# A blocked attention scan: six sweeps a block instead of eight, the next block's opening moved ahead of the convergence flag, and masks carried as contraction rows

**Trace summary.** How to read it: one execution, slowest core, us unless ns; L and a number is a source line. 1 busy time by engine, 2 the same in 40 slices (tenths; PEclk the granted TensorE clock), 3 DMA queues, 4 the chain that set the end, 5 groups by cost and what they waited for, 6 DMA issues and landing times.

```text
span 2201.5 us, 43763 instructions
## 1 busy us (share of the span) xinstructions
PE 1809.2 (82%) x13421; PEld 1549.8 (70%) x13421; DVE 1169.8 (53%) x3698; ACT 688.2 (31%) x1681; POOL 710.2 (32%) x1039
## 2 busy tenths in 40 slices
PE   5688899999999999999748899999999999992000
PEld 4577788888888888888635787788888787881000
DVE  2244455555555555555578545544555545444665
ACT  3422233333333333333200344333443344340000
POOL 1222233333333333333301412322132213105786
PEclk9878899999999999999968999999999999996555
DMA  5500000000000000000000121212121221105444
GB/s 128 151 2 10 0 10 10 10 10 10 10 10 10 10 10 10 5 5 10 11 10 10 49 67 58 78 49 85 40 78 48 77 87 42 48 27 157 134 124 128
DMA packets 81156, 100.28 MB, mean 46 GB/s; under 512 B 16561, under 2 KB 70578, under 8 KB 80946
## 3 DMA queue, kind: packets, MB, share of 16 engines
q1 hardware_dynamic: 68786, 65.68, 9.5%
q0 software_dynamic: 12288, 33.57, 5.4%
HBM read 65.67 MB, written 33.56 MB: 45 GB/s over the span
## 4 chain that ended last, share of the span: by engine, by line
PE 59%; issue 18%; POOL 10%; DVE 8%; ACT 3%; DMA 1%; ACTq 0%; POOLq 0%; DVEq 0%; SPq 0%
PE bank L477 58%; POOL wbuf L455 5%; POOL shift_mask L381 2%; DVE h_low L1265 2%; POOL rstd L357 2%; ACT h_high L946 1%; DVE stat L1014 1%; ACT Apart L866 1%; DVE w_low L1253 1%; PE bank L768 1%; DVE Asb L1035 1%; ACT arena L830 1%; DVE mv L1016 1%; POOL vare L355 1%; DVE col L1031 1%
## 5 line engine op out<-in xcount | busy, mean ns | idle before, releaser
L477 PE MATMUL bank<-w_both,h_high 128*128 128x512 f32 x1024 | 370.9, 404 | 28.8 <-DVE h_low L1265 16.3
L871 ACT ACTIVATE Ein<-bank,col 128x128 f32<-128x128 f32 x508 | 186.8, 368 | 516.6 <-PE bank L477 470.5
L951 ACT ACTIVATE arena<-bank,b1T 128x512 f32<-128x512 f32 x256 | 176.6, 690 | 548.3 <-PE bank L477 548.3
L1265 DVE TENSOR_TENSOR h_low<-arena,h_high 128x512 fp32r<-128x512 f32 x256 | 200.8, 796 | 232.9 <-ACT h_high L946 232.9
L430 POOL DMA_INDIRECT stage<-x_rows,slot_token x128 | 137.7, 1076 | 517.4 <-PE bank L768 386.7
L477 PE MATMUL bank<-w_both,h_low 128*128 128x256 f32 x1024 | 289.7, 283 | 0.0
L477 PE MATMUL bank<-X,Ein 128*128 128x97 f32 x1784 | 277.7, 279 | 1.8 <-ACT Ein L871 1.4
L477 PE MATMUL bank<-Asb,cst 128*128 128x97 f32 (+1 forms) x1536 | 261.2, 293 | 0.0
L477 PEld LDWEIGHTS bank<-w_both,h_high 128*128 128x128 f32 x1024 | 195.2, 191 | 78.8 <-DVE h_low L1265 21.3
L477 PEld LDWEIGHTS bank<-X,Ein 128*128 128x128 f32 x1784 | 240.0, 196 | 3.3 <-DVE X L1033 3.1
L477 PEld LDWEIGHTS bank<-Asb,cst 128*128 128x128 f32 x1536 | 203.7, 193 | 28.0 <-issue 13.4
(11 more groups left out here) (171 smaller groups left out, 2954.1 us busy)
## 6 DMA issues: line engine op xcount, KB each, us to landing
wbuf<-in_L_ffn_w SPq DMA_DIRECT2D x16, 1024.0 KB, 8.0
expert_out<-orow SPq DMA_DIRECT2D x32, 512.0 KB, 3.0
stage<-in_L_attn_feature SPq DMA_DIRECT2D x64, 128.0 KB, 2.6
x_rows<-xs SPq DMA_DIRECT2D x16, 512.0 KB
out<-stage SPq DMA_DIRECT2D x64, 128.0 KB, 2.6
xs<-x_rows SPq DMA_DIRECT2D x8, 512.0 KB, 8.5
stage<-x_rows,slot_token POOLq DMA_INDIRECT x128, 2.8
wbuf<-expert_out,slot_get POOLq DMA_INDIRECT x128, 2.9
```

The lines of the kernel that those rows point to most:

```text
L477: return pe.matmul(o, l, r, start=start, stop=stop, **kw)
L871: act.activation(Ein[k % 2][:], ps_na[k % 2][:, 0:P], ACT.Exp, scale=rz).then_inc(e_done, 1)
L951: act.activation(h_raw[:, m, :], ps_h[m % len(ps_h)][:], ACT.Relu, bias=b1T[:, bass.ds(e, 1), m:m + 1].rearrange("p o m -> p (o m)")).then ...
L1265: v.tensor_tensor(h_low[:, m, :], h_raw[:, m, :], h_high[:, m, :].bitcast(F32), ALU.subtract).then_inc(h_ready, 1)
```

**Timings so far.**

| | us |
|---|---|
| median of three runs | 2198.73 (2197.14 to 2203.28) |
| profiled execution, own time | 2203.28 |
| its span | 2201.5 |
| TensorE busy (matmuls) | 1809.2 |
| VectorE busy | 1169.8 |
| GpSimd busy | 710.2 |
| ScalarE busy | 688.2 |

**Computes.**

```python
def step(buf, q_i):
    ki = jnp.concatenate([buf, jnp.zeros((B, 1, D), feature.dtype)], axis=1)
    scores = jnp.einsum('bwd,d->bw', q_i[:, None, :] * ki, w2_w) + w2_b[0]
    alpha = jax.nn.softmax(scores, axis=1)
    v_i = jnp.einsum('bwd,bw->bd', ki, alpha)
    new_buf = jnp.concatenate([buf[:, 1:, :], v_i[:, None, :]], axis=1)
    return (new_buf, v_i)
...
qs = jnp.transpose(q_local[:, W:, :], (1, 0, 2))
_, vs = jax.lax.scan(step, init_buf, qs)
v_local = jnp.concatenate([feature[:, :W, :], jnp.transpose(vs, (1, 0, 2))], axis=1)
y = jnp.tanh(v_local) * feature + feature
return _layer_norm(y, ln_g, ln_b)
```

**Patch.** A block has six sweeps, of which the last makes the row product alone and writes its rows straight into `R`; the comparison is again between sweeps 4 and 5. In each sweep the row product is issued ahead of the score product, and the constants of the next sweep behind both. The additive masks and the shift, before added by identity matmuls of `shift_mask` and `Rz`, become further rows of the contraction of the score matmuls (64 rows become 68 or 100), and the zero key becomes a product over four rows. After the last sweep TensorE transposes the coefficients, makes the next block's `old1` scores, sums the flag and adds the next block's first constants, and then reads the flag; the loop undoes and redoes these where more sweeps are wanted. The score product has 132 columns, not 128. The shift moves from VectorE to GpSimd, both layer-norm scalings from VectorE to ScalarE, and the layer-norm work lags one or two blocks further behind. Twelve small loads at the start bring the mask rows. The diff is cut to its core; of the loop for more sweeps only what stands above is told.

```diff
--- before.py
+++ after.py
@@ -25,10 +25,13 @@
 BIG = 1e15
 GX = S + W
 COL_1 = GX
-AG, AB, AZ = 0, P, P + GX
-ALEN = AZ + 1
-FIXED = 8
-CHECKED = 5
+G1 = S + 1
+AG, AB = 0, B * G1
+ALEN = AB + GX + 1
+FIXED = 6
+FULL = FIXED - 1
+AUG = W + B
+AUG_STEP = AUG + S
 PAIRS = (S - FIXED) // 2
 TOL = 2.0 ** -23
 GROUP = 4
...
+        zrow = sb("zrow", [AUG, GX + 1])
+        zexp = sb("zexp", [AUG, P])
...
-            def masks(nb):
-
-                pool.wait_ge(shift_kept, nb)
-                for r in range(2):
-                    last = pool.tensor_tensor(shift_mask[r][:].rearrange("p (b i) -> p b i", b=B),
-                                              mask_old[r].rearrange("p (b i) -> p b i", b=B),
-                                              Rz[:, 0:S].unsqueeze(1).to_broadcast([P, B, S]), ALU.add)
-                last.then_inc(masks_ready, 1)
-
+            def shifts(nb):
+
+                hold(pool, "pool", win_max, nb)
+                pool.tensor_scalar(mxb, mx, 0.0, w2b_sb[:], ALU.max, ALU.add).then_inc(win_maxb, 1)
+                hold(pool, "pool", win_maxb, nb)
+                pool.tensor_scalar(shift_b[:], mask_b[:], mxb, None, ALU.subtract).then_inc(shift_ready, 1)
+                hold(pool, "pool", shift_ready, nb)
+                pool.tensor_scalar(Dn[:], const("step"), shift_b[:, B:B + 1], None, ALU.mult).then_inc(step_ready, 1)
+
+            def scan_block(n, p):
+                if row(n, 3):
+                    ln_affine(n - 3)
+                    ln_residual(n - 3, row(n, 4))
+                if scanned(n + 1):
+                    shifts(n)
+                if row(n, 3):
+                    inv_std(1, n - 3)
+                if row(n, 2):
+                    inv_std(0, n - 2)
+                if scanned(n + 2):
+                    hold(pool, "pool", v_done, (n - 1) * 2 + 1)
+                    fetch_s0(n + 2, p)
+                if row(n, 3):
+                    keep_x1(n - 3)
...
-            def weigh(k, weights, rows_, start, stop):
-
-                b_sum = mm(ps_nb[k % 2][:, 0:GX + 1], weights, rows_[:, 0:GX + 1], start=start, stop=stop)
-                a_sum = mm(ps_na[k % 2][:, 0:P].rearrange("p (b i) -> p b i", b=B), weights, every(rows_[:, 0:S]),
+                return a.unsqueeze(1).to_broadcast([P, B, G1])
+
+            def weigh_a(k, weights, rows_, start=False, stop=True):
+
+                a_sum = mm(ps_na[k % 2][:, 0:AB].rearrange("p (b i) -> p b i", b=B), weights, every(rows_[:, W:GX + 1]),
                            start=start, stop=stop)
                 if stop:
+                    a_sum.then_inc(a_psum, 1)
+
+            def weigh_b(k, weights, rows_, start=False, stop=True):
+
+                b_sum = mm(ps_nb[k % 2][:, 0:GX + 1], weights, rows_[:, 0:GX + 1], start=start, stop=stop)
+                if stop:
                     b_sum.then_inc(b_psum, 1)
-                    a_sum.then_inc(a_psum, 1)
-
-            def const_part(k, part):
-
+
+            def const_a(k, part):
+                mm(ps_na[k % 2][:, 0:AB], ident, part[:, AG:AG + AB], stop=False)
+
+            def const_b(k, part):
                 mm(ps_nb[k % 2][:, 0:GX + 1], ident, part[:, AB:ALEN], stop=False)
-                mm(ps_na[k % 2][:, 0:P], ident, part[:, AG:AG + P], stop=False)
-
-            def sweep(t0, k, nb, slot):
-
-                if k >= 2:
-                    pe.wait_ge(x_done, t0 + k)
-                    pe.wait_ge(e_done, t0 + k)
-                    if k == 2:
-                        pe.wait_ge(a_kept, nb)
-                        pe.wait_ge(b_kept, nb)
-                    const_part(k, Asb)
-                else:
-                    if k == 1:
-                        const_part(1, Apart)
-                    weigh(k, Eold[1][:], R[slot], False, k == 0)
-                if k >= 1:
-                    pe.wait_ge(x_done, t0 + k + 1)
-                    pe.wait_ge(e_done, t0 + k + 1)
-                    weigh(k, Ein[(k + 1) % 2][:], X[(k + 1) % 2], False, True)


             def prep_window(nb, q):

                 hold(pe, "pe", sblk_ready, nb)
                 for b in range(B):
-                    last = mm(ps_win_scores[S * b:S * (b + 1), :], sblk[q][:, S * b:S * (b + 1)],
-                              Ct[:, :, S * b:S * (b + 1)])
+                    last = mm(ps_win_scores[S * b:S * (b + 1), :], sblk[q][0:W, S * b:S * (b + 1)],
+                              Ct[0:W, :, S * b:S * (b + 1)])
                 last.then_inc(win_scored, 1)

             def prep_shift(nb):
-                pe.wait_ge(shift_ready, nb)
-                mm(ps_shift, const("same"), Dn[:]).then_inc(shift_psum, 1)
-
-            def key_scores(r, nb, q, slot, out_all, out_own, done_all, done_own):
-
-
-                mm(out_all, Ct[:, slot, :], sblk[q][:], start=False).then_inc(done_all, 1)
+                hold(pe, "pe", step_ready, nb)
+                mm(ps_turned, shift_b[:, 0:B], ident)
+                mm(ps_zrow, own_b[:], Dn[:]).then_inc(turned_psum, 1)
+
+            def key_scores(k_all, q, slot, out_all, out_own, done_all, done_own):
+
+                mm(out_all, Ct[0:k_all, slot, :], sblk[q][0:k_all, :]).then_inc(done_all, 1)
                 for b in range(B):
-                    last = mm(out_own[S * b:S * (b + 1), :], Ct[:, slot, S * b:S * (b + 1)],
-                              sblk[q][:, S * b:S * (b + 1)], start=False)
+                    last = mm(out_own[S * b:S * (b + 1), :], Ct[0:AUG, slot, S * b:S * (b + 1)],
+                              sblk[q][0:AUG, S * b:S * (b + 1)])
                 last.then_inc(done_own, 1)

-            def prep_old0_shift(nb):
-                pe.wait_ge(masks_ready, nb)
-                mm(ps_old, ident, shift_mask[0][:], stop=False)
-                mm(ps_old0n, ident, Rz[:, 0:S], stop=False)
-
             def prep_old0(nb, q, slot):
-                key_scores(0, nb, q, slot, ps_old, ps_old0n, old0_all, old0_psum)
-
-            def prep_const(nb, slot, part):
-
-                o = ps_a[:, AG:AG + P]
-                oe = o.rearrange("p (b i) -> p b i", b=B)
-                if part == 0:
-                    pe.wait_ge(zero_ready, nb)
-                    pe.wait_ge(e0_ready, nb)
-                    pe.wait_ge(r0_ready, nb)
-                    mm(o, ident, const("mask_in"), stop=False)
-                    mm(oe, D0[:], every(Rz[:, 0:S]), start=False, stop=False)
-                elif part == 1:
-                    mm(oe, Eold[0][:], every(R[slot][:, 0:S]), start=False)
-                else:
-                    o = ps_a[:, AB:AB + GX + 1]
-                    mm(o, D0[:], Rz[:], stop=False)
-                    mm(o, Eold[0][:], R[slot][:], start=False).then_inc(const_psum, 1)
+                hold(pe, "pe", turned_kept, nb)
+                key_scores(AUG_STEP, q, slot, ps_old, ps_old0n, old0_all, old0_psum)
+
+            def prep_zero(nb):
+                pe.wait_ge(zrow_ready, nb)
+                pe.wait_ge(e0_ready, nb)
+                hold(pe, "pe", zexp_ready, nb)
+                a = ps_a[:, AG:AG + AB].rearrange("p (b i) -> p b i", b=B)
+                every_zero = zrow[W:AUG, W:GX + 1].unsqueeze(1).to_broadcast([B, B, G1])
+                mm(a, zexp[W:AUG, :], every_zero, stop=False)
+                mm(a[:, :, 0:S], ident, const("mask_in").rearrange("p (b i) -> p b i", b=B), start=False, stop=False)
+
+            def prep_const(nb, slot):
+                pe.wait_ge(r0_ready, nb)
+                a = ps_a[:, AG:AG + AB].rearrange("p (b i) -> p b i", b=B)
+                mm(a, Eold[0][:], every(R[slot][:, W:GX + 1]), start=False)
+                mm(ps_a[:, AB:ALEN], zexp[W:AUG, :], zrow[W:AUG, :], stop=False)
+                mm(ps_a[:, AB:ALEN], Eold[0][:], R[slot][:], start=False).then_inc(const_psum, 1)

             def load_flag(c):
                 hold(pe, "pe", flag_ready, c)
@@ -648,59 +660,124 @@
                 pe.wait_ge(dmax_ready, c)
                 mm(ps_flag, dgt, one).then_inc(flag_psum, 1)

-            def scan_block(n, p, prep):
-
+            def old1_scores(nb, q, c):
+
+                pe.wait_ge(apart_ready, nb)
+                if row(nb, 4):
+                    pe.wait_ge(lg_kept, nb - 2)
+                hold(pe, "pe", ct_ready, c)
+                key_scores(AUG, q, 1 - q, ps_old, ps_old1n, old1_psum, old1n_psum)
+
+            def first_const():
+                const_a(0, Apart)
+                const_b(0, Apart)
+
+            def turn_coefs(p, t):
+                hold(pe, "pe", x_done, t)
+                pe.transpose(ps_ct, R[p][:, 0:W], ident).then_inc(ct_psum, 1)
+
+            def sweeps(n, p, prep):
                 nb = n - 1
+                c = checks(pe, n, extra)
                 t0 = pe.snap(extra) + (n - 2) * FIXED
-                pe.wait_ge(apart_ready, nb)
-                mm(ps_old, ident, shift_mask[1][:], stop=False)
-                mm(ps_old1n, ident, Rz[:, 0:S], stop=False)
-                hold(pe, "pe", ct_ready, nb)
```

(272 more changed lines are left out.)

281 lines of the change are left out of this document (170 added, 111 removed).

**Estimate beforehand.** The scan's 62 serial blocks were taken as the bound: 15.0 us falling to 13.1 saves 1.9 us each, 118 us; loads and drain may return 5 us, giving 2086 us, range 2040 to 2150.

**After the run.** The kernel now needs 1.4% more time.

The changed kernel takes 1.0139 times the time of before (95% interval 1.0109 to 1.0169): 1.4% slower, where 5% faster had been forecast. The profiled execution took 2229.04 us with a span of 2227.2, against 2203.28 and 2201.5. Its four executions took 2229.04, 2229.73, 2291.53 and 2363.68 us (median 2260.63), with a mean granted clock of 0.848 in the shortest and 0.782 in the longest; the ratio is of the two short ones, at 0.848 and 0.850.

What follows compares the result with a forecast made beforehand.

Steps and rivals of the forecast that it cites:

- Two sweeps of 1.68 us go, 3.4 us a block: In each scan block, two of the sweep-to-sweep steps, 1.68 us each, disappear, taking away 3.4 us a block.
- The turn grows from 3.56 to 5.3 us, the flag's reading at 1.4 us: From last sweep to next block's first: the flag, formerly hidden under sweeps 6 and 7, is exposed; 1.4 us for reading.
- Five steps of 7.8 us in all: The steps between a block's six sweeps: fillers squeezed together, but mask matmuls vanish and constants leave the chain; 7.8 us.
- The clock as the way to the other side: Rival: idle at each turn lowers TensorE's clock from 0.98 towards half; block over 16 us, end near 2270 us; slower 0.09.
- Few extra passes: The loop for more sweeps: its passes were to stay few.
- the 13.1 us: Forecast time of one scan block after the change, with a turn of about 5.3 us and five steps of 7.8 us.

**Why the prediction was wrong: it set the clock aside, and five steps put at 7.8 us took 10.06.**

The main cause of the measured outcome is TensorE's granted clock. In the kernel before it stayed full (1.00 from 270 to 1000 us of the scan); after the change it fell to half in each turn between blocks and was 0.83 in the mean. With six products a block added whose results are never read, two while TensorE waits for the transposed coefficients and four ahead of the flag's reading, the clock was 0.99, the block fell from 15.36 to 14.04 us, and the kernel took 2153.67 us, 0.9786 of the time before, where the change as made takes 1.0139. The loss of 1.3 us a block is larger than the 0.9 us that six sweeps save with the clock held (14.95 less 14.04).

Point by point:

- **Two sweeps of 1.68 us go, 3.4 us a block.** Right as the work removed, but not as time: with the pauses filled the five steps take 9.06 us, and the seven of before took 11.47, 2.4 us more. The removed sweeps were also what hid the flag and kept TensorE going.
- **The turn grows from 3.56 to 5.3 us, the flag's reading at 1.4 us.** Its 5.31 us in the mean are the forecast's number, partly by luck: each turn runs 2.2 to 3.9 us at half clock. At full clock, with the pauses filled, it takes 4.92 us, 0.4 less. The flag's reading, with four products behind it, costs about 1.0 us: with the flag not read, two turns at full clock took 3.73 and 4.10 us, for 4.70 and 5.14 with it read.
- **Five steps of 7.8 us in all.** This step failed: they measured 10.06 us. 1.00 us of the excess is half clock, since the same steps take 9.06 us with the pauses filled; nearly all of it lies in the first step, where the same four products take 1.21 us at half clock and 0.69 at full. Most of the rest is in the step from sweep 2 to 3: 3.12 us, where 7.8 us over five steps allow 1.56. The shift was moved to GpSimd, whose three small operations take 0.31, 0.33 and 0.37 us with 0.2 us between them, and TensorE stood 0.92 us for them; VectorE had done the like in 0.21, 0.21 and 0.24. The layer-norm statistics of 0.43 and 0.18 us, which follow the shift in VectorE's order, then stood ahead of the next reciprocal. The estimate was made from TensorE's amounts of work, and the move of the shift to another engine was not costed. The wait is not worth 1.56 us, though: with the six products in place and the window scores one sweep earlier, so that the shift is ready in time, this step fell to 2.28 us, the first grew by 0.45, and the blocks at full clock went from 13.87 to 13.36 us. The shift put back on VectorE was not run.
- **The clock as the way to the other side.** It was named, with 2270 us, and set aside because the stretch ahead of the scan held 0.91 with TensorE busy 83 of 130 us. That reading failed: a mean over 130 us says nothing of a scan that pauses in each block. In the scan TensorE was busy 852.79 of 980 us and still got only 0.82. Better rows were in the trace of the kernel before: the scan's first six blocks make an extra pass of the loop, with an exposed flag behind it, and there the clock fell six times between 131 and 258 us. Windows around the second of these falls:

```profile
153.00:155.00 2.00, 0.19 (x2) 0.09 (x2) 0.30 (x2) 0.00 (x0) 0.00 (x0) 0.99 0.00 0
155.00:158.00 3.00, 2.55 (x16) 1.94 (x17) 0.38 (x3) 0.28 (x1) 0.00 (x0) 0.50 0.00 0
158.00:161.00 3.00, 3.00 (x15) 3.00 (x16) 1.31 (x6) 0.52 (x2) 0.41 (x2) 0.50 0.00 0
```

  TensorE is busy 0.19 us of the first 2 us, and then has half clock for the next 6.
  The change puts pauses into every block, shorter than this one: 0.79 us until the transposed coefficients are there, 0.92 us for the shift, and one at the flag. The Trainium skill, "TensorE: Matmul & The Clock Gate", section "What's actually happening", says that the throttled state is the default and activity releases it. The two levels and the recovery in this trace agree; with the window scores earlier and the pauses unfilled, though, TensorE was busy for all of the 10 us from 360 to 370 and still at 0.50. The Trainium skill, "TensorE: Matmul & The Clock Gate", section "A second HAM failure mode: psum-queue depth-cycling", tells of short pauses between groups of matmuls that make the clock go back and forth. The trace agrees: around one turn five windows of 2 us have 1.00, 0.80, 0.50, 0.85 and 1.00.
- **Few extra passes.** Right: six, as before; five of the blocks with them took 121.8 us for 117.9.

How much each pause counts: with only the four products ahead of the flag's reading the block was 14.57 us and the clock 0.95, so filling that pause first gives back 0.79 of the 1.32 us, and filling the wait for the transposed coefficients as well the rest. But the pauses are not a simple sum. With the flag not read the clock still fell, to 0.77 in one execution. With the window scores moved one sweep earlier, which takes only the wait for the shift away, four executions took 2360.34 to 2439.42 us, for 2229.04 to 2363.68, and 31 of 55 blocks of the profiled one ran at half clock from end to end. The same edit together with the six idle products helped (2141.16 us). Why the clock holds less well after such an edit when the pauses are unfilled is not shown by any run and stays open.

What was left of the 13.1 us once the clock was held: the blocks at full clock took 13.87 us, their steps 8.96 for 7.8 and the turn 4.92 for 5.3, so the two errors partly cancel. The kernel's 2153.67 us would still have been outside the range. With the window scores earlier as well, the blocks at full clock took 13.36 us and their steps 8.44. With the layer-norm statistics also one sweep earlier they took 13.37 us: the step from sweep 2 to 3 fell to 1.79 us and the next rose to 1.96. TensorE was then busy 699.40 of 730 us, so the rest is most likely its own queue, which no run took out.

**What to carry to other kernels.**

Before work is taken off a busy TensorE, look at the pauses that it leaves and at the granted clock where the kernel already pauses in this way, in windows as short as the pauses; a mean over a stage hides it. Where a pause can't be removed, fill it with products that nobody reads: here that turned a loss of 1.4% into a gain of 2.1%, and the executions drew together, from 2229.04 to 2363.68 us without them to 2146.55 to 2157.78 with them. How few products would do was not tried beyond leaving two out. And judge a fix of one wait at a held clock: with unfilled pauses the wait's removal took the shortest execution from 2229.04 to 2360.34 us, and with filled ones the median from 2153.67 to 2141.16.

**What the runs showed of the hardware that was not expected.**

Removing a wait from TensorE (the window scores one sweep earlier, nothing filled) slowed the kernel by more than the change itself had: 2360.34 us in the shortest execution for 2229.04, and in the profiled one, of 2426.3 us, the clock was 0.61 in the scan for 0.83. A block at half clock throughout took 21.2 or 21.6 us there, and TensorE, busy for all of the 10 us from 360 to 370, stayed at half clock. With six idle products a block added, blocks at full clock took 13.1 to 13.6 us.

The comparison of two sweeps, of the same shape in both kernels, took three times as long after the change, in each of the 55 blocks without extra passes. The tile view of `dif`, before and after (minimum, median and maximum in ns):

```profile
L1040 DVE TENSOR_TENSOR dif<-X x68: 224/225/226, 122.5 to 1084.0; 128x64 f32<-128x64 f32 x68
```

```profile
L1150 DVE TENSOR_TENSOR dif<-X,R x68: 224/750/757, 118.8 to 1111.6; 128x64 f32<-128x64 f32 x68
```

The timeline after has the reason beside it:

```profile
602.99 0.72 POOL L380 TENSOR_TENSOR tn<-tn,g_sb 128x256 f32<-128x256 f32 x1
...
603.05 0.75 DVE L1150 TENSOR_TENSOR dif<-X,R 128x64 f32<-128x64 f32 x1
```

GpSimd's multiplication began 0.06 us earlier, and VectorE's operation ended 0.09 us after it. The Trainium skill, "SBUF — State Buffer", section "SBUF: two separate sides", describes a port pair shared by VectorE and GpSimd as a lock that is held for a whole instruction, taken by a VectorE operation with two SBUF inputs against a GpSimd operation that reads SBUF; the rows agree, 0.75 us for 0.22. The copy of the transposed coefficients stands behind this comparison, so part of the 0.53 us is in the turn; no run took it out.
